# Splitting the diagonals of the first 32 units between ScalarE and VectorE, and moving the first two weight computations forward

## The diff under test

For units 0 to 31 ScalarE makes diagonals 0 to 7 and VectorE, in `spread`, diagonals 8 to 15. In those slots ScalarE makes its eight right behind the exponentials of the slot and no longer at its end, and all of its graph masks come at the end of the slot. At the start, the weights of unit 0 are divided after the second choice and those of unit 1 after the third, where before both came after the fifth; ScalarE's diagonals of units 0 and 1 move in the same way.

```diff
+SHARED = 4
...
+    US = NH * SHARED
...
             def sum_rows(n):
                 if n.late:
-                    pe.wait_ge(diag_late, n.u - UA + 1)
+                    pe.wait_ge(diag_dve, n.u - UA + US + 1)
                 else:
-                    pe.wait_ge(diag_ready, n.u + 1)
+                    pe.wait_ge(diag_act, n.u + 1)
+                    if n.u < US:
+                        pe.wait_ge(diag_dve, n.u + 1)
...
             def diagonals(n):
-                for k in range(TOPK):
+                for k in range(TOPK // 2 if n.u < US else TOPK):
                     ins = nc.scalar.activation(diag[:, n.d, k, :], ident[:], ACT.Copy, scale=wts[:, n.ring, k:k + 1])
-                ins.then_inc(diag_ready, 1)
+                ins.then_inc(diag_act, 1)
...
             def slot(n, nxt, ahead, diag_for=None, early_masks=None, late_masks=None, kept=None, roots=()):
-                if early_masks is not None:
+                shared = diag_for is not None and not diag_for.late and diag_for.u < US
+                if shared:
+                    diagonals(diag_for)
+                elif early_masks is not None:
                     mask_pairs(*early_masks)
...
-                if diag_for is not None and not diag_for.late:
+                if diag_for is not None and not diag_for.late and not shared:
                     diagonals(diag_for)
-                if late_masks is not None:
+                if shared and early_masks is not None:
+                    mask_pairs(early_masks[0], late_masks[1])
+                elif late_masks is not None:
                     mask_pairs(*late_masks)
...
                 for u in range(AHEAD):
                     weights(unit(u))
-                for u in range(2):
-                    diagonals(unit(u))
+                    if 1 <= u <= 2:
+                        diagonals(unit(u - 1))
...
             def spread(n):
-                if not n.late:
+                if not n.late and n.u >= US:
                     nc.vector.tensor_scalar(wts[:, b, :], wexp[:, b, :], wrec[:, b:b + 1], None, ALU.mult).then_inc(wts_ready, 1)
                     return
                 after(mark(nc.vector.tensor_scalar(wts[:, b, :], wexp[:, b, :], wrec[:, b:b + 1], None, ALU.mult)))
+                k0 = 0
+                if not n.late:
+                    dve.sem_inc(wts_ready, 1)
+                    k0 = TOPK // 2
                 if not (isinstance(n.u, int) and n.u < 2):
                     dve.wait_ge(kv_ps, n.u - 1)
-                nc.vector.tensor_tensor(diag[:, n.d, :, :], ident_ps.unsqueeze(1).to_broadcast([P, TOPK, P]),
-                                        wts[:, b, :].unsqueeze(2).to_broadcast([P, TOPK, P]), ALU.mult).then_inc(diag_late, 1)
+                nc.vector.tensor_tensor(diag[:, n.d, k0:TOPK, :], ident_ps.unsqueeze(1).to_broadcast([P, TOPK - k0, P]),
+                                        wts[:, b, k0:TOPK].unsqueeze(2).to_broadcast([P, TOPK - k0, P]), ALU.mult).then_inc(diag_dve, 1)
...
                 for u in range(AHEAD):
                     choose(unit(u))
-                spread(unit(0))
-                spread(unit(1))
+                    if 1 <= u <= 2:
+                        spread(unit(u - 1))
```

More of the change, by code:

```diff
@@ L417, in build @@
         wts_ready = sem("wts_ready")
-        diag_ready = sem("diag_ready")
-        diag_late = sem("diag_late")
+        diag_act = sem("diag_act")
+        diag_dve = sem("diag_dve")
         kv_ps = sem("kv_ps")
```

## What the kernel has to compute

```python
def reference(x, adj, W, a, gamma, beta, Wq_pk, pk_keys, Wq, keys_table, values_table, Wo):
    x = x + gnn(layernorm(x), adj, W, a, gamma, beta)   # masked softmax over neighbours, 4 heads
    y = layernorm(x)[None]
    b, n, d = y.shape                                    # 1, 3327, 128
    q = (y @ Wq).reshape(b, n, 8, 128) * 128 ** (-0.5)
    kv_scores, indices = pk(y, Wq_pk, pk_keys)           # 16 chosen rows a query and head, softmax weights
    ind = indices + (arange(8) * 128 ** 2)[None, None, :, None]
    k = einsum('bnhk,bnhkd->bnhd', kv_scores, keys_table[ind])
    v = einsum('bnhk,bnhkd->bnhd', kv_scores, values_table[ind])
    sim = where(causal, einsum('bihd,bjhd->bhij', q, k), neg)
    out = einsum('bhij,bjhd->bhid', softmax(sim), v)
    return x + (out.transpose(0, 2, 1, 3).reshape(b, n, 1024) @ Wo)[0]
```

## The kernel as it stood

| what | before |
|---|---|
| median of three runs | 4487.26 us |
| the profiled execution, its own time | 4471.05 us |
| its span in the trace | 4469.2 us |
| mean granted TensorE clock | 0.952 |
| busy: TensorE, VectorE, ScalarE, GpSimd | 87%, 78%, 52%, 71% |
| 177.4 to 905.0 us (727.6 us), busy: TensorE, VectorE, ScalarE, GpSimd | 551.5, 592.5, 467.6, 514.3 us |
| the 2200.0 to 3000.0 us stretch (800 us), busy: TensorE, VectorE, ScalarE, GpSimd | 770.5, 614.7, 310.9, 605.2 us |
| GpSimd idle until TensorE's row sums, 1000 to 2200 us | 50.6 us, 24 times |
| the same, 2200 to 4470 us | 3.2 us, 4 times |

### One profiled run, no edit

The page is one execution under the profiler, slowest core; times in us unless marked ns, Lnnn a source line. Parts: engine busy times, 40 slices in busy tenths (PEclk is TensorE's granted clock), DMA queues, the critical chain, the costliest instruction groups (busy, mean ns, idle before and its releaser), DMA issues.

```text
span 4469.2 us, 73885 instructions
## 1 busy us (share of the span) xinstructions
PE 3898.0 (87%) x22455; PEld 3139.8 (70%) x22455; DVE 3499.1 (78%) x12682; ACT 2310.9 (52%) x6450; POOL 3154.1 (71%) x3340
## 2 busy tenths in 40 slices
PE   5476778778888888889799999999999999999999
PEld 4365666666767767667677777777777777777777
DVE  7787888888888888787687777877778777787773
ACT  4366666666767677676434334343343433434433
POOL 0476677777777767666777777777777777777774
PEclk8688888989999999999999999999999999999999
DMA  2355555555555555555433434334333343343332
GB/s 74 87 163 149 147 158 159 162 171 164 167 171 176 165 171 174 162 157 170 149 106 106 120 106 119 107 106 120 106 115 110 106 120 105 107 119 106 106 105 76
DMA packets 278315, 588.85 MB, mean 132 GB/s; under 512 B 60304, under 2 KB 161552, under 8 KB 276752
## 3 DMA queue, kind: packets, MB, share of 16 engines
q0 software_dynamic: 159744, 436.42, 33.6%
q1 hardware_dynamic: 118160, 147.55, 10.6%
HBM read 569.45 MB, written 14.29 MB: 131 GB/s over the span
## 4 chain that ended last, share of the span: by engine, by line
PE 51%; DVE 14%; POOL 14%; ACT 11%; issue 8%; DMA 1%; DVEq 0%; POOLq 0%; ACTq 0%
PE ps L747 22%; POOL big L598 14%; PE ps L784 10%; PE ps L769 9%; ACT big L959 6%; DVE big L1233 3%; PE ps L774 3%; PE ps L675 3%; PE ps L677 1%; ACT big L1021 1%; PE ps L761 1%; PE ps L734 1%; DMA big<-adj_cols 1%; ACT big L997 1%; DVE hit L1432 1%
## 5 line engine op out<-in xcount | busy, mean ns | idle before, releaser
L598 POOL DMA_INDIRECT big<-kv_table,row_no x3328 | 3152.2, 947 | 1229.2 <-issue 1029.2
L747 PE MATMUL ps<-big 128*128 128x256 f32 x6656 | 1576.5, 398 | 245.6 <-ACT big L959 162.8
L747 PEld LDWEIGHTS ps<-big 128*128 128x128 f32 x6656 | 1325.0, 201 | 487.8 <-ACT big L959 190.1
L1010 ACT ACTIVATE big<-big,nmax 128x512 f32<-128x512 f32 (+3 forms) x784 | 520.6, 665 | 614.1 <-DVE nmax L1491 613.9
L769 PE MATMUL ps<-big 128*128 128x512 f32 (+3 forms) x1568 | 729.8, 576 | 113.4 <-DVE big L1475 105.8
L1475 DVE TENSOR_SCALAR_CACHE_REDUCE big<-ps 128x512 f32<-128x512 f32 x576 | 398.1, 691 | 521.8 <-PE ps L769 510.8
L784 PE MATMUL ps<-big 128*128 128x128 f32 x5616 | 756.3, 279 | 46.9 <-ACT big L1021 37.8
L784 PEld LDWEIGHTS ps<-big 128*128 128x128 f32 x5616 | 682.0, 192 | 86.4 <-ACT big L1021 70.2
L1021 ACT COPY big<-ps 128x512 f32<-128x512 f32 (+3 forms) x784 | 413.3, 542 | 471.5 <-PE ps L774 470.9
L1233 DVE SCALAR_TENSOR_TENSOR big<-ps,neg_d,big 128x256 bf16<-128x256 f32 x1352 | 541.3, 475 | 62.2 <-ACT big L946 59.2
L769 PEld LDWEIGHTS ps<-big 128*128 128x128 f32 x1568 | 244.3, 193 | 367.4 <-DVE big L1475 357.3
(11 more groups left out here) (152 smaller groups left out, 4142.2 us busy)
## 6 DMA issues: line engine op xcount, KB each, us to landing
big<-adj_cols SPq DMA_DIRECT2D x325, 256.0 KB, 3.7
big<-kv_table,row_no POOLq DMA_INDIRECT x3328
kv_spill<-big SPq DMA_DIRECT2D x48, 256.0 KB, 4.7
big<-kv_spill SPq DMA_DIRECT2D x8, 1536.0 KB, 7.3
big<-kv_spill SPq DMA_DIRECT2D x8, 1280.0 KB, 6.9
big<-kv_spill SPq DMA_DIRECT2D x8, 1024.0 KB, 6.0
big<-kv_spill SPq DMA_DIRECT2D x8, 768.0 KB, 5.4
big<-kv_spill SPq DMA_DIRECT2D x8, 512.0 KB, 4.3
```

Source lines behind the costliest of these rows:

```text
L598: nc.gpsimd.indirect_dma_start(rows_of(n)[:, k, :], None, kv_table[:, :], bass.IndirectOffsetOnAxis(ap=row_no[:, n.ring, k:k + 1], axis=0) ...
L747: mm = pe.matmul(ps[:, B_KV, 0:256], diag[:, n.d, k, :], rows[:, k, :], start=(k == 0), stop=(k == TOPK - 1))
L1010: nc.scalar.activation(prob[:, c * 512:c * 512 + w], prob[:, c * 512:c * 512 + w], ACT.Exp, bias=nmax[:], accum_out=rpart[:, c:c + 1]).the ...
```

## Forecast, written ahead of the run

The prediction took GpSimd's gathers to bound the kernel, with 41.0 us of waits the most to regain. Start 11 us plus slots 21 us made 32 us: 4487 - 32 = 4455 us, range 4437 to 4474 us, 8 times in 10.

## On the chip

The edit saved 0.78% of the run time.

The kernel after takes 4449.57 us (median of four runs, 4446.7 to 4457.41) against 4488.1 us before: a ratio of 0.9922, 95% interval 0.9909 to 0.9934. Beside the later experiments it was timed again: 4447.42 us against 4478.26 us, 0.9928 (0.9911 to 0.9944). That is 31 to 39 us less.

What follows compares the result with a forecast made beforehand.

Steps and rivals of the forecast that it cites:

- The step that failed: Slots of the first 32 units: diagonals ready one slot early, so TensorE gains up to 4 us of slack a slot.
- The start: Unit 0's row sum begins near 167 us instead of 182.3 us; the 11.1 us wait for the third unit's buffer goes.
- A rival: Start, from a follow-up's forecast: the row sums' lead also removes most later waits, 20 to 27 us less; no chance given.
- The slots: First 32 units: TensorE catches up after long slots at pass ends, removing 21 of the remaining 30 us of waits.
- Who sets the time: Whole kernel: GpSimd sets the time, its 3328 gathers with issue filling some 4180 of the 4469 us.
- The bound of 41 us: GpSimd's eleven waits for row buffers before 1000 us, 41.0 us, are the most the change can give back.
- 1.15 us a unit: First 32 units: work added on VectorE, half of 2291 ns a unit, 37 us in all, fitting into its idle time.
- The strongest way to the other side: First 17 slots: VectorE becomes the limit, slots take 1.5 us longer each, kernel 4500 us; slower was given 0.03.
- their later masks: Slots of the first 32 units: masks come later in the slot but still ahead of the gates; no separate size given.
- Kept to the end: After the first 32 units: the 32 us gain stays to the end, since gathers run back to back behind it.

## Looking back

### Why the prediction was right, and where it was not

The forecast was 4455 us (4437 to 4474 us), 32 us less; measured were 4449.6 us, 31 to 39 us less in two comparisons. Its sum held, but the mechanism that it gave for the larger part of it did not, and that part was a choice (21 of 30 us of waits) and no working: that it came out near the 19.5 us measured is in part luck.

**The main cause.** In the first 32 units the chain that set the pace went back and forth between ScalarE's sixteen diagonals (4.8 us a unit, 19% of the chain between 200 and 770 us) and TensorE's row sums (24%). On ScalarE the masks, the exponentials and the copies that TensorE's next matmuls need stand in the same queue. Half of the diagonals on VectorE take 2.4 us a unit off it. Counted between GpSimd's first gathers, the slots from unit 2 to unit 20 took 21.7 and 22.1 us each in the two traces of before, where a unit's gathers take 20.0 us, and fall to 20.9 and 20.7 us; GpSimd's waits for free row buffers shrink from 41 and 48 us to 13 and 10 us. With the sharing alone, ScalarE's eight left where the sixteen had been, and the early start, the kernel took 4448.5 us, the same as the whole change (4447.4 us on the same chip). Of the gain the early start alone brings 10.8 us, and the change within the slots, without the early start, 19.5 us.

**The step that failed.** The prediction said that the diagonals, being made behind the exponentials, would be ready one slot before they are needed, and that TensorE's slack came from that. They are ready earlier, but this is not what brings the time. With all sixteen moved there and none on VectorE, together with the early start, the kernel took 4476.2 us against 4478.3 us before, no better than the early start alone (4468.3 us against 4479.0 us). In ordinary slots TensorE did get its slack: from 560 to 770 us its row sums began 2 to 3 us after the last gather for them. But in the long slots between 330 and 560 us, where GpSimd has 27.7 of the 30 us that it waits for row buffers in the kernel before once the start is over, TensorE then waited 55.8 us for the copy of the keys, which stood behind masks and diagonals on ScalarE (before: 37.1 us for diagonals and 11.9 us for the copy). There reordering only moved the wait, and work taken off ScalarE shortened the loop. The masks were moved along with the diagonals, and how much of this is theirs is not shown.

**The start.** Forecast was that dividing the first two units' weights earlier would let the first row sum begin near 167 us and take away an 11.1 us wait. It began at 169.1 us, the wait went, and alone this brought 10.8 us (4468.3 us). A rival, that the earlier row sums would also spare the later waits, fell: with the start alone GpSimd's wait at unit 12 was 14.4 us, against 9.5 and 14.9 us before.

**The slots.** Forecast were 21 of the remaining 30 us of waits; with ScalarE's and VectorE's halves in the slots but the start as before, the kernel took 19.5 us less (4459.6 us). What is left of GpSimd's waits belongs, as forecast, to the long slots around the ends of the graph's passes: the two over 2 us are 2.2 us at 390 us and 7.5 us at 520 us (1.9 and 5.4 us in the second trace).

**Who sets the time.** The prediction said that GpSimd sets it from the start, and that its 41 us of waits are the most to be had. For the kernel after this holds in the main: with half of the first 32 units' gathers left out it reaches unit 32 some 30 us sooner, and takes 4430.5 us. For the kernel before it does not hold in that stretch: with the same half left out it took 4479.8 us, no less than whole. There two limits of nearly the same length stood side by side, and the chain through ScalarE and TensorE was the longer one. The bound of 41 us was not broken, since the gathers are the floor under what a shorter chain can give, although the waits differ from run to run (41 and 48 us).

**VectorE.** Forecast were 1.15 us a unit, hidden in idle time; measured are 1.23 us. The strongest way to the other side, VectorE becoming the limit, did not come about, but it is close: VectorE is busy for 533 of 585 us (185 to 770 us), in the second trace of after its gates have 15.5% of the chain where the gathers have 16.0%, and once half of the gathers are gone the chain runs through it, at 19.9 us a unit. The gates did not wait longer for their later masks: their idle time fell from 62 to 18 us. The Trainium skill, page "VectorE: DVE Perf Modes", section "The TRN2 errata", gives (N + 151) / 0.96 ns for an fp32 `tensor_tensor` add; by that the estimate for 1024 elements is 1224 ns and for 2048 it is 2291 ns. The traces, where the operation is a product with one input in PSUM, show 1224 to 1226 ns and 2291 ns, and agree. Halving the operation left a little more than half of its time.

**Kept to the end.** The prediction's reason, gathers that run back to back behind the first 32 units, is not quite so: between 1000 and 2200 us GpSimd still waits 51 and 54 us for row sums before, and 52 and 56 us after. As these waits hardly changed, the gain was kept. In the second pair of traces 35.4 us at unit 32 are 36.1 us at the last gather. In the first pair 26 us became 17 us; 7 us of the loss arose in the units after the 96th, 5 us of them because a gather took 949 ns in that one execution of the kernel after and 946 ns in the others compared here.

**What stays open.** TensorE's granted clock between 200 and 770 us was 0.87 and 0.85 in the two traces of before and 0.88 in both of after. The clock stands at 2.4 GHz or at 1.2 GHz there, and it has a price: the row sum at 675.5 us of the kernel before, at 2.4 GHz throughout, took 7.19 us, and the one at 572.4 us, whose first 5.8 us were at 1.2 GHz, took 10.03 us. Whether part of the gain came by way of the clock, or the clock rose because TensorE waited less in the long slots, no run here separates.

### What to carry to other kernels

When a wait names an instruction, ask whether it is its place or its length that is in the loop: if the engine's other work stands in the same loop, moving the instruction can hand the wait to whatever comes behind it, as in the long slots here, where taking work off that engine helped. Look where the waits that cost time stand before judging a move by an average slot. When two limits are of nearly equal length, thin out each of them in turn, in the kernel before and in the changed one, as here the gathers: a cut that gives nothing before and some 17 us after (0.9888 against 0.9922 to 0.9928) tells which one is on top. A single trace of each kernel can be off by half of the effect (here 14 us between the first two, 34 us between the second two); count the waits that should have vanished, and trace both kernels twice.

### What the runs showed that was not expected

Executions of one unchanged kernel differ in single waits at the same place: GpSimd's wait at unit 12 was 9.5 us in one and 14.9 us in another, with unit 32 reached 6 us apart. The granted clock of TensorE in the 30 us up to the end of that wait was 0.83 in the first and 0.71 in the second (0.75 with the start alone, where the wait was 14.4 us). The same goes for whole executions: of 21 of the kernel before on one chip, the seven with a mean granted clock of 0.952 or 0.953 took 4470.8 to 4479.0 us and the six with 0.949 took 4481.2 to 4487.2 us. Which of the two, the clock or the wait, leads is not shown.

GpSimd's gathers have two paces, 946 and 949 ns by their median, one or the other for a whole execution and both seen in the kernel after. On 3328 gathers the difference is 9.5 us (3161.2 against 3151.7 us busy in the two traces of after), over a quarter of the effect that was measured here.
